# Last router of a four-layer fused kernel on raw rows and mean-free columns, in the stage before; normalization on ScalarE; two small chains of VectorE behind the block indices

**Trace summary.** How to read it: one execution, slowest core, us unless ns; L and a number is a source line. 1 busy time by engine, 2 the same in 40 slices (tenths; PEclk the granted TensorE clock), 3 DMA queues, 4 the chain that set the end, 5 groups by cost and what they waited for, 6 DMA issues and landing times. The chain is left out here.

```text
span 856.9 us, 9591 instructions
## 1 busy us (share of the span) xinstructions
PE 636.9 (74%) x2846; PEld 400.6 (47%) x2849; DVE 637.5 (74%) x1324; ACT 357.3 (42%) x608; POOL 203.5 (24%) x203
## 2 busy tenths in 40 slices
PE   5769789999974537699747788988981685429991
PEld 3435445555544426467635455555450132325550
DVE  6799778968859887795556897978848988653434
ACT  4151847545413422545323656555622454403220
POOL 0000004434410000585550001010110255015651
PEclk9889989999987656799969898989985576559995
DMA  9500005655749024256210234242622500102225
GB/s 259 132 0 6 1 25 111 139 119 118 141 117 296 0 66 152 74 138 146 88 55 1 67 81 92 58 99 50 148 50 50 144 23 1 49 12 81 93 74 172
DMA packets 61687, 75.54 MB, mean 88 GB/s; under 512 B 16635, under 2 KB 42115, under 8 KB 60998
## 3 DMA queue, kind: packets, MB, share of 16 engines
q1 hardware_dynamic: 48470, 45.96, 19.1%
q0 software_dynamic: 13168, 28.97, 16.7%
HBM read 47.77 MB, written 10.36 MB: 68 GB/s over the span
## 5 line engine op out<-in xcount | busy, mean ns | idle before, releaser
L568 PE MATMUL ps<-hT,regA 128*128 128x512 f32 x256 | 118.3, 606 | 6.8 <-DVEq L665 6.1
L2007 PE MATMUL ps<-regA,regD 128*34 128x256 f32 x256 | 69.6, 396 | 14.6 <-DVE h L2133 10.7
L568 PEld LDWEIGHTS ps<-hT,regA 128*128 128x128 f32 x256 | 49.4, 194 | 60.4 <-issue 56.1
L581 PE MATMUL ps<-regA,regC 128*128 128x256 f32 x256 | 61.6, 384 | 3.2 <-DVE x L677 1.2
L581 PEld LDWEIGHTS ps<-regA,regC 128*128 128x128 f32 x256 | 47.0, 190 | 24.9 <-DVE regC L706 11.2
L754 POOL TENSOR_TENSOR regB<-regB,W1q 128x512 f32<-128x512 f32 x19 | 24.1, 1266 | 134.3 <-DVEq L696 134.3
L497 ACT ACTIVATE regC<-ps 128x512 f32<-128x512 f32 x32 | 19.0, 597 | 79.9 <-PE ps L568 79.8
L1854 ACT ACTIVATE regA<-ps 128x512 f32<-128x512 f32 x64 | 38.0, 596 | 30.8 <-PE ps L1993 29.9
L1807 POOL DMA_DIRECT2D yssm<-regC x13 | 15.6, 1201 | 136.4 <-DVE regC L2154 120.0
L693 DVE TENSOR_TENSOR_SCAN regB<-regB 128x512 f32<-128x512 f32 x38 | 44.5, 1212 | 4.0 <-DVE regB L686 3.6
L2113 DVE TENSOR_REDUCE regC<-ps 128x4 f32<-128x960 f32 x64 | 40.0, 683 | 7.2 <-PE ps L1957 7.2
(11 more groups left out here) (424 smaller groups left out, 1572.8 us busy)
## 6 DMA issues: line engine op xcount, KB each, us to landing
yssm<-regB POOLq DMA_DIRECT2D x19, 512.0 KB, 5.1
regC<-bc_rows SPq DMA_DIRECT2D x26, 256.0 KB, 3.7
yssm<-regC POOLq DMA_DIRECT2D x13, 512.0 KB, 6.9
W1q<-bc_rows SPq DMA_DIRECT2D x19, 256.0 KB, 3.2
regB<-in_L_w SPq DMA_DIRECT2D x4, 1088.0 KB, 11.7
y_rows<-regA SPq DMA_DIRECT2D x31, 128.0 KB
regB<-in_L_w SPq DMA_DIRECT2D x1, 2176.0 KB, 13.1
regC<-in_L_W SPq DMA_DIRECT2D x2, 1024.0 KB, 9.9
```

The lines of the kernel that those rows point to most:

```text
L568: m = nc.tensor.matmul(ps[:, 2 + 2 * (u % 2) + j, :], w[:, k * 2048 + c * P:k * 2048 + (c + 1) * P], hT[:, k, hf * HALF:(hf + 1) * HALF], ...
L581: m = nc.tensor.matmul(ps[:, t // 2, (t % 2) * D:(t % 2 + 1) * D], itm[:, u % 2, t * P:(t + 1) * P], WDv[:, c // 2, c % 2, :], start=(c == ...
L2007: m = nc.tensor.matmul(ps[0:VW, 6 + j % 2, (n % 2) * S:(n % 2 + 1) * S], vaug[:, 2 * b + kt, hd, :], prob[:, n % 4, kt * S:(kt + 1) * S], ...
```

**Timings so far.**

| what | value |
|---|---|
| time, median of 3 runs | 853.74 us (852.14 to 858.6) |
| profiled execution, span | 856.9 us |
| busy: PE, DVE, ACT, POOL | 636.9, 637.5, 357.3, 203.5 us |
| stage 6 | about 730 to 742 us, granted TensorE clock 0.50 |
| stage 7, entry to router's end | 742 to 753.5 us, clock 0.65 |
| stage 7, indices to first gather | 753.5 to 770 us, clock 0.50 |
| stage 7, experts | 770 to 838 us, clock 0.97, PE busy 66.9 of 68 us |
| stage 7, results collected and stored | 838 to 857 us |

**Computes.**

```python
def _layernorm(x, axis=-1, eps=1e-05):
    m = jnp.mean(x, axis=axis, keepdims=True)
    v = jnp.var(x, axis=axis, keepdims=True)
    return (x - m) / jnp.sqrt(v + eps)
...
    def _L3_ffn_ref(x, gate_w, gate_proj, up_proj, down_proj):
        F_DIM = 176
        E = 8
        TOPK = 2
        ...
        router_logits = x_flat @ gate_w.T
        top_w, sel = jax.lax.top_k(router_logits, TOPK)
        top_w = jax.nn.softmax(top_w, axis=-1)
        ...
        h = jax.nn.silu(g) * u
        eo = jnp.einsum('enf,edf->end', h, down_proj)
        out = jnp.einsum('end,ne->nd', eo, tw)
...
    x = x + jnp.tanh(g_xattn[3]) * _L3_xattn_ref(ctx_1024, _layernorm(x, axis=-1), ...)
    x = x + jnp.tanh(g_ffn[3]) * _L3_ffn_ref(_layernorm(x, axis=-1), ...)
```

**Patch.**

- Stage 5 loads the last router `rt7` at its start; it was the last of the expert weights' loads.
- Stage 6 averages `rt7` over its 256 rows with a matmul against 1/256, and VectorE subtracts that. As each batch of `x` is finished, TensorE turns its raw rows, ScalarE copies them to `hT`, and TensorE multiplies them by the centred router into PSUM bank 0, in program order between the turns of the gated rows.
- Stage 7 starts without `h`: VectorE goes from the statistics to the logits and their two largest; then it finishes scale and bias, and ScalarE writes `h` (which is now used only through `h_rows`). `tri` and `ones` keep their values from stage 3.
- In stages 3 and 7 alike, the expert number of each block (`le`, `eb`, `ebi`) and the rows' weights (`wk`) are computed after the row numbers `rowid` instead of before. In stage 3 both stand ahead of `prepare_keys`.
- In stage 7 the difference of the two logits is multiplied by the row's 1/sd before the exponential.

```diff
-        def stage6():
+        def stage6(s_rt7):
             ar = Arena(regC)
             sil, gated = ar.take([NT, D]), ar.take([NT, D])
-            s_sil, s_gt, s_gP, s_x, s_v = (sem("s6_" + n) for n in ("sil gt gP x v").split())
+            s_sil, s_gt, s_gP, s_x, s_v, s_mean, s_cm, s_rtc, s_rawP, s_rawT = (
+                sem("s6_" + n) for n in ("sil gt gP x v mean cmean centred rawP rawT").split())
             with nc.Block("stage6") as block:
+                @block.gpsimd
+                def _(pool):
+                    nc.gpsimd.memset(cnt1[:, :], 1.0 / D).then_inc(s_mean, 1)
+
                 @block.scalar
                 def _(act):
                     for t in range(NT):
                         nc.scalar.activation(sil[:, t, :], x[:, t, :], ACT.Silu, scale=lnsd[:, 0, t:t + 1],
                                              bias=lnsd[:, 1, t:t + 1]).then_inc(s_sil, 1)
+                    for b in range(B):
+                        act.wait_ge(s_rawP, b + 1)
+                        nc.scalar.copy(hT[:, :, b * S:(b + 1) * S], turned(4 + b)).then_inc(s_rawT, 1)
 
                 @block.tensor
                 def _(pe):
-                    for b in range(B):
+                    pe.wait_ge(s_rt7, 16)
+                    pe.wait_ge(s_mean, 1)
+                    for k in range(KD):
+                        m = nc.tensor.matmul(ps[:, 3, 0:NE7], cnt1[:, :], rt7[:, k, :], start=k == 0, stop=k == KD - 1)
+                    m.then_inc(s_cm, 1)
+
+                    def turn_gated(b):
                         pe.wait_ge(s_gt, 2 * b + 2)
                         for l in range(2):
                             for k in range(KD):
@@ -1035,9 +1049,38 @@
                                                         gated[:, 2 * b + k, l * P:(l + 1) * P], ident[:, :])
                         m.then_inc(s_gP, 1)
 
+                    def turn_raw(b):
+                        pe.wait_ge(s_x, b + 1)
+                        for l in range(2):
+                            for k in range(KD):
+                                m = nc.tensor.transpose(ps[:, 4 + b, k * 2 * P + l * P:k * 2 * P + (l + 1) * P],
+                                                        x[:, 2 * b + l, k * P:(k + 1) * P], ident[:, :])
+                        m.then_inc(s_rawP, 1)
+
+                    def route(b):
+                        pe.wait_ge(s_rawT, b + 1)
+                        if b == 0:
+                            pe.wait_ge(s_rtc, 1)
+                        for t in (2 * b, 2 * b + 1):
+                            for k in range(KD):
+                                nc.tensor.matmul(ps[:, 0, t * NE7:(t + 1) * NE7], hT[:, k, t * P:(t + 1) * P], rt7[:, k, :],
+                                                 start=k == 0, stop=k == KD - 1)
+
+                    for b in range(B + 2):
+                        if b < B:
+                            turn_gated(b)
+                        if 1 <= b <= B:
+                            turn_raw(b - 1)
+                        if b >= 2:
+                            route(b - 2)
+
                 @block.vector
                 def _(dve):
                     v = Steps(dve, s_v)
+
+                    dve.wait_ge(s_cm, 1)
+                    nc.vector.tensor_tensor(rt7[:, :, :], rt7[:, :, :], ps[:, 3, 0:NE7].unsqueeze(1).broadcast_to([P, KD, NE7]),
+                                            ALU.subtract).then_inc(s_rtc, 1)
                     for b in range(B + 1):
                         for k in range(KD if b < B else 0):
...
 
-        LOADS7 = 1 + 2 * len(row_runs(F7, NE7, False)) + len(row_runs(F7, NE7, True))
+        LOADS7 = 2 * len(row_runs(F7, NE7, False)) + len(row_runs(F7, NE7, True))
         UW7, NB7 = 4 * F7 + 2 * D, (KD_SLOTS + NE7 * (P - 1)) // P
         W7 = regA[:, 0:NE7 * UW7]
...
                              src[r % P:r % P + n, r // P, 4 * P:]).then_inc(s_w7, 16)
-            sp.dma_start(rt7[:, :, :], a["L3_router"]).then_inc(s_w7, 16)
 
...
@@ -1304,6 +1346,7 @@
              s_xTp, s_xT, s_gu, s_sil, s_itm, s_iTp, s_iT, s_y, s_yo, s_x) = (sem(f"{tag}_" + n) for n in (
                  "var sd h hTp hT v lg ein exp hrow unit both rank tokr ohr inv eb rid "
                  "xTp xT gu sil itm iTp iT y yo x").split())
+            s_nb = None if shared else sem(f"{tag}_nb")
             s_got = [sem(f"{tag}_got{i}") for i in range(NG)]
             s_st = [sem(f"{tag}_stored{i}") for i in range(NY)]
             s_yk = [sem(f"{tag}_yk{i}") for i in range(NT)]
...
@@ -1376,9 +1419,15 @@
                 @block.scalar
                 def _(act):
                     norm_on_scalar(act, s_var, s_sd)
-                    for i in range(NT // 2):
-                        act.wait_ge(s_hTp, i + 1)
-                        nc.scalar.copy(hT[:, :, i * 2 * P:(i + 1) * 2 * P], turned(2 + i)).then_inc(s_hT, 1)
+                    if shared:
+                        for i in range(NT // 2):
+                            act.wait_ge(s_hTp, i + 1)
+                            nc.scalar.copy(hT[:, :, i * 2 * P:(i + 1) * 2 * P], turned(2 + i)).then_inc(s_hT, 1)
+                    else:
+                        act.wait_ge(s_nb, 1)
+                        for t in range(NT):
+                            nc.scalar.activation(h[:, t, :], x[:, t, :], ACT.Identity, scale=lnsd[:, 0, t:t + 1],
+                                                 bias=lnsd[:, 1, t:t + 1]).then_inc(s_h, 1)
                     act.wait_ge(s_ein, 1)
                     if shared:
                         nc.scalar.activation(ex, lg, ACT.Exp).then_inc(s_exp, 1)
...
@@ -1432,21 +1481,22 @@
 
                 @block.tensor
                 def _(pe):
-                    turn_on_tensor(pe, h, 2, s_h, lambda t: t + 1, s_hTp)
-                    pe.wait_ge(s_hT, NT // 2)
                     pe.wait_ge(s_weights, 16 * loads)
-                    for t in range(NT):
-                        for k in range(KD):
-                            m = nc.tensor.matmul(ps[:, 6, t * E:(t + 1) * E], hT[:, k, t * P:(t + 1) * P],
-                                                 router[:, k, :], start=k == 0, stop=k == KD - 1)
-                    m.then_inc(s_lg, 1)
+                    if shared:
+                        turn_on_tensor(pe, h, 2, s_h, lambda t: t + 1, s_hTp)
+                        pe.wait_ge(s_hT, NT // 2)
+                        for t in range(NT):
+                            for k in range(KD):
+                                m = nc.tensor.matmul(ps[:, 6, t * E:(t + 1) * E], hT[:, k, t * P:(t + 1) * P],
+                                                     router[:, k, :], start=k == 0, stop=k == KD - 1)
+                        m.then_inc(s_lg, 1)
 
                     if with_w5:
                         pe.wait_ge(s_ctx, 4)
                         pe.wait_ge(s_cw, 3)
                         for b in range(2):
                             project_keys(pe, b, s_k4)
-                    pe.wait_ge(s_unit, 3)
+                    pe.wait_ge(s_unit, 3 if shared else 1)
                     pe.wait_ge(s_both, 1)
                     flat = both.rearrange("p t e -> p (t e)")
                     nc.tensor.matmul(ps[:, 7, 0:NT * E], tri[:, :], flat, start=True, stop=False, skip_group_check=True)
...
@@ -1530,18 +1580,21 @@
                 @block.vector
                 def _(dve):
                     v = Steps(dve, s_v)
-                    norm_on_vector(dve, v, s_var, s_sd, s_h, have_stats=not shared)
-                    nc.vector.tensor_scalar(tri[:, :], iota[:, :], pcol[:, 0:1], None, ALU.is_gt).then_inc(s_unit, 1)
-                    nc.vector.memset(ones[:, :], 1.0).then_inc(s_unit, 1)
+                    if shared:
+                        norm_on_vector(dve, v, s_var, s_sd, s_h)
+                        nc.vector.tensor_scalar(tri[:, :], iota[:, :], pcol[:, 0:1], None, ALU.is_gt).then_inc(s_unit, 1)
+                        nc.vector.memset(ones[:, :], 1.0).then_inc(s_unit, 1)
+                    else:
+                        aggregate(v, range(NT), s_var)
                     nc.vector.memset(unit, 1.0).then_inc(s_unit, 1)
                     if scatter:
                         v.link(nc.vector.tensor_scalar(spare, iota[:, 0:32], float(P), pcol[:, 0:1], ALU.mult, ALU.add))
                     if with_w5:
                         center_weights(dve, v, s_cw)
 
-                    dve.wait_ge(s_lg, 1)
-                    psl = ps[:, 6, 0:NT * E].rearrange("p (t e) -> p t e", e=E)
+                    psl = ps[:, 6 if shared else 0, 0:NT * E].rearrange("p (t e) -> p t e", e=E)
                     if shared:
+                        dve.wait_ge(s_lg, 1)
                         v.link(nc.vector.tensor_tensor(lg, psl, bias[:, :].unsqueeze(1).broadcast_to([P, NT, E]), ALU.add))
                         v.link(nc.vector.tensor_reduce(col[:, 0, :], lg, AX.X, ALU.max))
```

(53 more changed lines are left out.)

**After the run.** Change in run time: -0.57%.

The changed kernel takes 852.12 us (median of 20 runs, 846.9 to 857.13). The kernel before, run beside it, takes 857.5 us (20 runs, 851.34 to 867.53). The ratio is 0.9943, with a 95% interval of 0.9923 to 0.9963: 4.9 us faster (3.2 to 6.6). Measured again on another chip, the ratio was 0.9927 (0.989 to 0.9964). Ratios and intervals come from the fast runs alone (those within 1.5% of the fastest of their kernel), so they are not quotients of the medians given beside them.

What follows compares the result with a forecast made beforehand. From stage 6 to stage 7's first gather the prediction saw no full engine, only one chain setting the end. It summed 853.7 - 5.9 (stage 7) + 1.3 (stage 3) = 849.1 us and predicted 849.0 us, range 845.8 to 852.4.

Steps and rivals of the forecast that it cites:

- the gain of stages 6 and 7: Logits of stage 7 reach VectorE 5.8 us earlier, at 747.6 us; with the index chain, 5.9 us gained.
- TensorE would set stage 6's pace: Stage 6: TensorE needs 2.9 us per batch against VectorE's 2.1, so it ends near 746.4 instead of 742.0 us.
- The index chain: Stage 7, logits to first gather: scale and bias add 0.45 us, weights and block experts moved behind give back 0.6.
- the forecast's way to a slower end: ScalarE's later h holds stage 7's first gather, stage 6 stretches at half clock, stage 3's loss doubles: about 856 us.
- The loss in stage 3: Stage 3: row numbers 0.9 us earlier, but keys' root and first block copy about 1.7 us later; 1.3 us lost.
- The forecast's total of 4.6 us: Whole kernel: 5.9 us gained in stage 7 less 1.3 us lost in stage 3, from 853.7 to 849.1 us.

**Why the forecast had the right size and the wrong terms.**

- **The main cause.** The kernel gains because TensorE's turns and the last router's matmuls run beside VectorE in the gated stage, and the normalization leaves the way to the logits. From x complete to the logits took 12.42 us before and 3.78 us after. With the router's work put behind x again, everything else as changed, it was 8.66 us and the ratio went from 0.9943 (0.9923 to 0.9963) to 0.9996 (0.996 to 1.0032). With the normalized rows put back on VectorE ahead of the logits it was 7.41 us, ratio 0.9962 (0.9921 to 1.0003). The two parts, 4.88 and 3.63 us, add up to 8.51 of the 8.64 us. These shares are shown by the traces; the ratios bear out the first part, with intervals that just touch, and do not resolve the second. The moved chains alone gave no gain (1.0023, 0.9976 to 1.007).
- **The step that failed: the gain of stages 6 and 7, forecast at 5.9 us, was 9.06 us in the traces.** The forecast took the cost of turns and router matmuls from rows of the kernel before, 0.87 us for four turns and 1.2 us for a batch's router part (the row holds 32 matmuls, eight to a batch, where the forecast divides by 16; a quarter of 4.85 us is 1.2 all the same), and concluded that TensorE would set stage 6's pace and end it near 746.4 us. Those rows stood at mean clocks of 0.55 and 0.74. The added work kept TensorE busy between the gated turns, and from 736.79 us on its clock stood at 0.97: four turns took 0.66 us, a batch's router part 0.96. That the added work brought the clock is borne out by eight traces: the last gated turns took 0.66 us in the five with it between them, and 1.11 to 1.12 us in the three without it, one of which has the same instructions with the router's work behind x. TensorE's round of a batch took 2.11 us (gated turns at 736.79 and 738.90), no more than VectorE's, the last addition to x came no later (740.94 against 741.01), and stage 7 was entered at 743.65, 2.75 us before the forecast's time. That is most of the 3.2 us that the term was short. What stood behind x was one batch alone: its turns (0.66 us), ScalarE's copy (0.58) and its router part. The page "TensorE: Matmul & The Clock Gate" of the Trainium skill (section "What's actually happening") says that the array's clock has two levels, 1.2 GHz when idle and 2.4 GHz when busy; the 0.52 and 0.97 of the two halves of stage 6 agree.
- **The baseline row was itself one of several.** The gain from x to logits was counted against a router of 4.85 us. With only VectorE's two chains moved, so with the same router code, it took 7.00 us, at a clock of 0.50 throughout, and x to logits was 14.78 us. So in single executions the change takes away between 8.6 and 11 us here.
- **The index chain came out as forecast.** Two small instructions for scale and bias were added, and the weights' and block experts' chains moved behind: 0.15 us of gain forecast, 0.35 measured. That ScalarE's rows, finished at 751.35 us, hold the first gather at 758.50 was the forecast's way to a slower end; the gather was released by the row numbers, and with the rows written by VectorE ahead of the logits instead, the way from the logits to the gather got only 0.31 us shorter (13.47 instead of 13.78), with the two instructions for scale and bias gone from it.
- **The loss in stage 3 was real, and its cause the one forecast.** Row numbers came 0.92 us earlier after the logits (0.9 forecast), but VectorE did 2.8 us of moved work before the keys, and ScalarE copies the first block's rows only after the keys' root. That copy came 1.93 us later (1.7 forecast), and the experts' first products 1.19 us later, since TensorE before had waited 1.45 us for the second block's gather ahead of them. With nothing but the moved chains changed it came 1.69 us later, and with the old order back in stage 3 it was at 20.85 and 20.87 us, as before. The length of the stage was 110.03, 111.18 and 110.44 us in the three traces with the old order, and 111.84, 111.47, 111.69, 111.83 and 112.26 in the five with the new one: 1.3 us more in the mean, which is the forecast's term, though the longest of the three and the shortest of the five lie only 0.3 us apart. In time the old order gave 0.9889 (0.9842 to 0.9937) and 0.9901 (0.9866 to 0.9936), lower than with the new one each time, with intervals that overlap. The Trainium skill's page "PSUM — Partial Sum Buffer" (section "Engine vs sequencer instructions") states that ScalarE's queue is strictly first in, first out; TensorE's idle time of 2.18 us, released by that copy, agrees.
- **What the sum hides: the total came out near by luck.** 9.06 us gained and 1.3 to 1.8 us lost would be some 7.5 us, a ratio of 0.991. Timed were 0.9943 (0.9923 to 0.9963) and 0.9927 (0.989 to 0.9964). The forecast's total of 4.6 us met the first with a gain that was 3.2 us too small and with losses, unforecast, that took the surplus away again. The first interval leaves 0.991 out, the second holds it. One loss is in the traces: the experts' first results are scattered 13.01 to 13.47 us after the first gather in the six traces with the router out of stage 7, and 12.53 and 12.62 in the two with it in place. In the first 5.88 us of the experts' products the clock was 0.60 to 0.68 in those six and 0.79 in the two, and the scatters behind keep that delay of 0.4 to 0.9 us; why the clock rises later there was not tested. The rest, up to 2 us, is not explained. Stages without a line of the change differ by more from trace to trace: stage 0 took 39.45 to 44.76 us over all eight traces, and stage 4 took 204.98 us before and 206.34 after, and 197.8 to 206.3 over all. Whether the change shifts the clocks of stages 4 and 5, or they vary by themselves, stays open. They did not follow stage 3's order: with the old one back, stage 4 took 206.2 us in one trace and 197.8 in the other.
- **The time itself.** 849.0 us was forecast from a baseline of 853.74 us, the median of three runs; that is a ratio of 0.9945. Twenty runs of the baseline gave 857.5, and the changed kernel took 852.12, which the range of 845.8 to 852.4 held only just. The forecast called a change within 1% likely, and it is one; what it did not say is that 0.6% would be clear of the spread.

**What to carry to other kernels.**

When work moves into a stage where an engine idles, price it with rows from a stretch with the clock that the new density will bring, not with rows from the old sparse one; and give both, since the same 32 matmuls took 3.8 to 7.0 us here. When a helper serves two stages, follow the moved lines in both: what hides beside a gather in one stood ahead of an engine's whole program in the other. Undoing the order in stage 3 alone gave 0.9889 and 0.9901, the lowest ratios measured, though their intervals overlap that of the changed kernel.

**What the runs showed of the hardware that was not expected.**

- The same 32 router matmuls (128x8 outputs in float32) took 3.81 us at a mean clock of 0.92, 4.85 at 0.74 and 7.00 at 0.50. Time times clock is 3.5 to 3.6 us each time, although each matmul writes only eight columns.
- TensorE's clock was raised by work that moved in between its other work: the last gated turns took 0.66 us where raw turns and router matmuls stood between them, and 1.11 to 1.12 where they did not. In stage 7, which that work had left, the first 5.88 us of the experts' products then ran at 0.60 to 0.68 of the full clock instead of 0.79.
- A stage of about 82 us that no edit touched took 87.16 us in one execution, with its clock at 0.50 instead of 0.64 in its main part, one of about 205 us took 197.8, and the first stage took anything from 39.45 to 44.76. On one core, single traces of such a kernel can't price a change below some 5 us by their spans; the stretches between the same two events can.
